# Attention 0 of a two-layer kernel: longer lags between the stages of a software pipeline, and another order of work on three engines

## The diff under test

The lags become 3 (turning), 4 (scores), 5 (normalising, which before was at the scores' lag plus one), 6 (turning the probabilities) and 7 (values). TensorE scores before it turns, and multiplies with the values before it turns the next probabilities. VectorE begins a slot with the maxima and the normalising, both ahead of the bias; the ropes, sums and weights move to other slots. ScalarE takes the exponentials after both copies, and rounds the weights in slot 1 in place of slot 4.

```diff
--- before.py
+++ after.py
@@ -694,7 +694,7 @@
         Q0 = QKT[:, 0, :]
         K0 = QKT[:, 1, :]
 
-        LAG_TURN, LAG_SCORES, LAG_TURN_P, LAG_VALUES = 1, 2, 4, 5
+        LAG_TURN, LAG_SCORES, LAG_NORMALISE, LAG_TURN_P, LAG_VALUES = 3, 4, 5, 6, 7
         B_PJ, B_QK, B_S, B_PT, B_CTX = 0, 2, 3, 5, 6
 
         def lagged(i, t, lag):
@@ -779,18 +779,18 @@
                     for t in range(T):
                         if real(i, H0):
                             project(i, p, t)
+                        h, u = lagged(i, t, LAG_SCORES)
+                        if real(h, H0):
+                            scores(h, 1 - p if t >= LAG_SCORES else p, u)
                         h, u = lagged(i, t, LAG_TURN)
                         if real(h, H0):
                             turn(h, u)
-                        h, u = lagged(i, t, LAG_SCORES)
+                        h, u = lagged(i, t, LAG_VALUES)
                         if real(h, H0):
-                            scores(h, 1 - p if t >= LAG_SCORES else p, u)
+                            values(h, 1 - p if t >= LAG_VALUES else p, u)
                         h, u = lagged(i, t, LAG_TURN_P)
                         if real(h, H0):
                             turn_p(h, u)
-                        h, u = lagged(i, t, LAG_VALUES)
-                        if real(h, H0):
-                            values(h, 1 - p if t >= LAG_VALUES else p, u)
                 step(0, 0)
                 step(1, 1)
                 with pe.Fori(2, H0 - 1, 2) as i:
@@ -862,27 +862,27 @@
 
                 def step(i, p):
                     for t in range(T):
-                        h, u = lagged(i, t, LAG_SCORES + 1)
+                        h, u = lagged(i, t, LAG_SCORES)
+                        if real(h, H0):
+                            maxima(h, u)
+                        h, u = lagged(i, t, LAG_NORMALISE)
                         if real(h, H0):
                             normalise(h, u)
                         if real(i, H0):
                             bias(i, p, t)
+                        if t == 1 and real(i - 1, H0):
+                            rope(i - 1, 1 - p, 0)
+                        if t == 5 and real(i - 1, H0):
+                            rope(i - 1, 1 - p, 1)
+                        if t == 2 and real(i + 1, H0):
+                            lower_weights(i + 1, 1 - p)
+                        if t == 4 and real(i, H0):
+                            square_sums(i, p, 0)
                         if t == 0 and real(i - 1, H0):
-                            rope(i - 1, 1 - p, 0)
-                        if t == 4 and real(i - 1, H0):
-                            rope(i - 1, 1 - p, 1)
-                        h, u = lagged(i, t, LAG_SCORES)
-                        if real(h, H0):
-                            maxima(h, u)
+                            square_sums(i - 1, 1 - p, 1)
                         h, u = lagged(i, t, LAG_VALUES + 1)
                         if u % 4 == 3 and real(h, H0):
                             copy_ctx(h, u // 4)
-                        if t == 4 and real(i, H0):
-                            square_sums(i, p, 0)
-                        if t == 6 and real(i + 1, H0):
-                            lower_weights(i + 1, 1 - p)
-                        if t == 0 and real(i - 1, H0):
-                            square_sums(i - 1, 1 - p, 1)
                 lower_weights(0, 0)
                 step(0, 0)
                 step(1, 1)
@@ -940,16 +940,16 @@
                         h, u = lagged(i, t, LAG_TURN)
                         if real(h, H0):
                             copy_qk(h, u)
+                        if t == 1 and real(i + 1, H0):
+                            upper_weights(i + 1, 1 - p)
+                        h, u = lagged(i, t, LAG_TURN_P)
+                        if real(h, H0):
+                            copy_pt(h, u)
                         h, u = lagged(i, t, LAG_SCORES)
                         if real(h, H0):
                             exps(h, u)
-                        h, u = lagged(i, t, LAG_TURN_P)
-                        if real(h, H0):
-                            copy_pt(h, u)
                         if t == 3 and real(i, H0):
                             square(i, p, 0)
-                        if t == 4 and real(i + 1, H0):
-                            upper_weights(i + 1, 1 - p)
                         if t == 7 and real(i, H0):
                             square(i, p, 1)
                 upper_weights(0, 0)
```

## The program it belongs to

```python
# attention of layer 0 (S=1024, HID=256, NH=16, HD=128, R=16, WIN=128)
q = (hidden_states @ Wq + bq).reshape(B, S, NH, HD).transpose(0, 2, 1, 3)
q = apply_rope(rmsnorm(q, qn_w), pos)
...
cs = jnp.where(cmask, jnp.einsum('bhsd,bcd->bhsc', q, ck) * scale, -1e9)
sink_s = jnp.einsum('bhsd,hd->bhs', q, sink_k) * scale
attn = jax.nn.softmax(jnp.concatenate([cs, sink_s[..., None]], axis=-1), axis=-1)
ctx_c = jnp.einsum('bhsc,bcd->bhsd', attn[..., :C], cv) + attn[..., C:] * sink_v[None, :, None, :]
lk = apply_rope(rmsnorm(heads(hidden_states @ Wlk + blk), kn_w), pos)
lv = heads(hidden_states @ Wlv + blv)
ls = jnp.einsum('bhsd,bhtd->bhst', q, lk) * scale
lattn = jax.nn.softmax(jnp.where(lmask, ls, -1e9), axis=-1)
merged = 0.5 * (ctx_c + jnp.einsum('bhst,bhtd->bhsd', lattn, lv))
out = merged.transpose(0, 2, 1, 3).reshape(B, S, NH * HD) @ Wo + bo
```

## The kernel as it stood

| | |
|---|---|
| median of 3 runs | 1491.9 us (1491.62 to 1492.45) |
| profiled execution | 1487.22 us, span 1485.5 us |
| mean granted clock of TensorE | 0.984 of full |
| busy over the span: TensorE / VectorE / ScalarE / GpSimd | 92% / 68% / 44% / 31% |
| stretch with attention 0 in full flow | about 300 to 650 us |

### Profiler output for the unedited kernel

One profiled execution on the slowest core, in us unless ns is written; L12 is line 12 of the kernel. 1 busy time (PEld: TensorE's weight loads), 2 busy tenths in 40 slices (PEclk: granted clock), 3 DMA queues, 4 the chain that ended last, 5 costly groups with the idle time before them and its releaser, 6 DMA issues. The chain is left out here.

```text
span 1485.5 us, 25181 instructions
## 1 busy us (share of the span) xinstructions
PE 1369.3 (92%) x6899; PEld 1045.8 (70%) x6899; DVE 1004.5 (68%) x2483; ACT 660.3 (44%) x1778; POOL 467.2 (31%) x1097
## 2 busy tenths in 40 slices
PE   4899999799999999998997999999999999999999
PEld 4688887688888888887875555565556555656577
DVE  5566564688888888886346676767676867676511
ACT  2333333355555555555003454545545453645520
POOL 2233130554455445443111223222222323231130
PEclk7899999999999999999999999999999999999999
DMA  6643420100100100000100002010101010101000
GB/s 189 160 135 89 134 58 16 33 17 16 32 16 16 32 16 27 20 0 1 45 4 17 8 8 60 16 32 16 31 15 31 15 31 8 38 8 44 23 22 22
DMA packets 48758, 55.83 MB, mean 38 GB/s; under 512 B 17720, under 2 KB 43408, under 8 KB 48688
## 3 DMA queue, kind: packets, MB, share of 16 engines
q1 hardware_dynamic: 48688, 55.04, 13.1%
HBM read 53.45 MB, written 1.31 MB: 37 GB/s over the span
## 5 line engine op out<-in xcount | busy, mean ns | idle before, releaser
L1688 ACT ACTIVATE PT<-PS 128x512 f32<-128x512 f32 (+3 forms) x384 | 185.2, 490 | 251.3 <-PE PS L1214 248.2
L1247 PE MATMUL PS<-PT,V 128*65 128x512 f32 (+3 forms) x768 | 290.0, 486 | 7.2 <-DVE BIG L1516 3.7
L1212 PE MATMUL PS<-QH,KHL 128*128 128x512 f32 (+3 forms) x384 | 199.0, 519 | 0.0
L1819 POOL TENSOR_SCALAR_AFFINE_SELECT PT<-PT 128x128 f32<-128x128 f32 x256 | 88.3, 352 | 350.1 <-ACT PT L1688 349.4
L1466 DVE CUSTOM_DVE_ANT_0 PS<-PS,MASKW 128x128 f32<-128x128 f32 (+3 forms) x256 | 126.1, 496 | 92.5 <-PE PS L1228 73.6
L1247 PEld LDWEIGHTS PS<-PT,V 128*65 128x65 f32 x768 | 98.4, 137 | 94.2 <-issue 45.7
L1228 PE MATMUL PS<-KHL,QH 128*128 128x512 f32 (+3 forms) x384 | 137.9, 360 | 8.4 <-DVE MN L1466 5.3
L924 ACT ACTIVATE PB<-PS,MX 128x256 f32<-128x256 f32 x128 | 60.8, 475 | 183.7 <-DVE MX L847 183.7
L1214 PE MATMUL PS<-QL,KH 65*128 65x512 f32 (+3 forms) x384 | 133.3, 348 | 0.0
L1807 POOL TENSOR_TENSOR TMP<-RAW,T 128x160 f32<-128x160 f32 x128 | 67.4, 548 | 161.4 <-DVE RAW L1482 97.2
L1470 DVE TENSOR_REDUCE MN<-PS 128x1 f32<-128x512 f32 x128 | 87.5, 683 | 30.8 <-PE PS L1228 30.8
(11 more groups left out here) (243 smaller groups left out, 3334.7 us busy)
## 6 DMA issues: line engine op xcount, KB each, us to landing
WR<-in_w SPq DMA_DIRECT2D x24, 384.0 KB, 3.3
ROWS<-reciprocals SPq DMA_DIRECT2D x32, 256.0 KB, 3.5
BIG<-routing_weights SPq DMA_DIRECT2D x16, 384.0 KB, 5.3
BR<-in_b SPq DMA_DIRECT2D x24, 192.0 KB, 3.3
BIG<-routing_weights SPq DMA_DIRECT2D x16, 256.0 KB, 4.8
BIG<-in_gate_t SPq DMA_DIRECT2D x8, 384.0 KB, 5.8
BIG<-in_up_t SPq DMA_DIRECT2D x8, 384.0 KB, 6.4
BIG<-in_down_t SPq DMA_DIRECT2D x8, 384.0 KB, 6.8
```

The costliest lines, as they stand in the source:

```text
L1212: nc.tensor.matmul(bank, KHL[:, p, j * P:(j + 1) * P], QH[:, hh, first:first + w], start=True, stop=False)
L1247: ins = nc.tensor.matmul(PS[0:HD1 + 1, B_O, first - half * 512:512], V1[:, p, j, :], PT[:, at:at + w], start=(j == 0), stop=end)
L1688: nc.scalar.activation(PT[:, at:at + w], PS[:, B_ST + c % 3, 0:w], ACT.Exp).then_inc(expd, 1)
L1819: g_.affine_select(out=x, in_=x, pattern=[[1, P]], compare_op=ALU.is_ge, fill=zero, base=0, channel_multiplier=-1).then_inc(kept, 1)
```

## Forecast, written ahead of the run

The prediction took a loop between VectorE and ScalarE to set attention 0's 3.37 us slot. Opening it to 3.10 us over 120 slots saves 32 us, less 1 us net at the end: -31 us, 1461 us, range 1450 to 1475.

## Timing with the edit

The kernel now needs 4.0% less time.

The changed kernel takes 1432.97 us (median of 4 runs, 1430.43 to 1434.58) against 1492.18 us for the kernel before: a ratio of 0.9601, 95% interval 0.9584 to 0.9618, or 59 us less. The forecast was 31 us less. The profiled execution of before, at 1487.22 us, lay 5 us under its timed median, so sums over the traces come to 54.7 and not to 59.

A forecast was written before the change was run, and what follows sets the result against it.

The forecast's parts named there:

- The direction: Whole kernel: faster by over 0.2% at 0.93, within 0.2% at 0.03, slower at 0.04.
- no engine was full: Middle of attention 0: TensorE busy 3.08 us and VectorE 2.85 us of each 3.37 us slot.
- a loop of VectorE's normalising, bias and maxima with ScalarE's exponentials: Attention 0: this loop between engines sets the 3.37 us slot; VectorE idles 42.3 us of 320 before its reciprocal.
- the slot would fall to what TensorE needs: Attention 0, with the loop open: 3.04 us for an undisturbed slot, taken as 3.10 us.
- 120 slots: Attention 0, heads 1 to 15 with everything in flight: 120 x (3.37 - 3.10) = 32 us saved.
- The slot after: Attention 0 after the change: 3.10 us, from 3.04 us plus occasional hold-ups by VectorE's slots with ropes or sums.
- The slot before: Middle of attention 0 before the change: 320 us / 95 = 3.37 us a slot.
- The fill: Start of attention 0's pipeline: no term in the sum, which counts about 120 slots of heads 1 to 15.
- The drain: End of attention 0's pipeline: two slots more, some 4 us, mostly given back by faster slots; 1 us net.
- The prediction's strongest way to a slower kernel: Attention 0: VectorE becomes the limit, slots stay 3.37 us, drain adds 4 us, 1496 us; slower had chance 0.04.

## Looking back

### Why the kernel became faster, and why the prediction fell short

**The direction was right, the mechanism only in part.** A slot is the work on one 128-row tile, eight slots a head. The prediction said that no engine was full, that a loop of VectorE's normalising, bias and maxima with ScalarE's exponentials set the slot, and that, once normalising stood behind the maxima, the slot would fall to what TensorE needs. The loop was real: with only the normalising moved behind the maxima, VectorE's wait before its reciprocal (42.3 us of 320) vanished. But the kernel then took 1471.5 us, and a head 25.89 us in place of 27.27, where the whole change reached 23.91. A second ring held the slot: the maxima still stood behind the bias, the exponentials waited for them (99.3 us of 270), and TensorE waited for ScalarE's copy behind the exponentials (14.8 us). With the orders of all three engines changed and the short lags kept, these two waits were 2.1 us and nothing, and a head took 25.44 us, now with 13.3 us of waits of TensorE for the rope. That opening one loop brings the slot down to TensorE's need is the step that failed in the mechanism; the whole change did it, as it opened the others too.

**The main cause.** The time fell by 59 us (54.7 in the traces) because two things come together. The new orders take the exchange between VectorE, ScalarE and TensorE out of the path that each slot had to pass through, and the longer lags take out TensorE's wait for the rope, the rotation of queries and keys. In full flow TensorE went from 45.66 to 50.00 us busy in 50 and VectorE from 42.27 to 48.98, and a head from 27.27 to 23.91 us. The orders alone, with short lags, gave 1464.9 us and 25.44 us a head, and left TensorE 13.3 us in 270, or 1.3 us a head, of waits for the rope. The lags alone gave 1595.4 us and 34.2 us a head: slower by 107 us than the kernel before, which took 1488.3 us beside them. Both together gave 1433.0 us. With VectorE's old order of normalising, bias and maxima put back into the changed kernel it took 1466.6 us, 34 us more. So neither half explains the result, and the lags are worth their 1.5 us a head only on top of the orders.

**Where the size went wrong.** The prediction took 120 slots x (3.37 - 3.10) us = 32 us, and 1 us back at the end, 31 us in all against 59 measured. Four terms were off.

- The slot after, 3.10 us, was the largest miss. It took one full slot of 3.04 us as the least that TensorE needs and put 0.06 us on top for VectorE's long slots. A full slot does take 3.03 us, but three of a head's eight slots are shorter, 2.80 to 2.92 us, as its first tile has no block behind it in scores, turning and values: with VectorE relieved of one operation TensorE needed 23.71 / 8 = 2.96 us. VectorE's unevenness cost 0.2 us a head, nearly all in the slot with the second rope (3.28 us in one head, 3.05 with VectorE relieved). Measured: 23.91 / 8 = 2.99 us, so 120 x 0.11 = 13 us were missed.
- The slot before was 27.27 / 8 = 3.41 us, not 3.37, which came from counting 95 records in a window of 320 us, ends included: 5 us.
- The fill was not in the sum. TensorE's wait for the first rope shrank from 6.06 to 1.79 us, and the first two heads took 33.15 us in place of 41.58: 5 us beyond the gain per slot that was counted for head 1. With the short lags put back the fill took 39.64 us and the wait 5.63 us, so this piece belongs to the lags.
- The drain, feared at 1 us net, came out better: head 15 and the drain fell by 5.0 us, against 3.4 us for eight slots, so it gave 1.6 us and cost nothing.

120 x 0.42 + 5.1 + 1.6, less the 2.4 us by which the stage began later, is the 54.7 us of the traces; the rest of the 59 is that the profiled execution of before lay 5 us under its median.

**The other side.** The prediction's strongest way to a slower kernel was that VectorE, at 2.85 of 3.04 us, would become the limit, with slots at 3.37 us. Half of that is true: VectorE is the limit now, by 0.2 us a head over TensorE, but at 2.99 us a slot, of which it is busy for 2.93 (264.49 of 270 us). With one projection matmul of six left out, a head still took 23.91 us and VectorE waited for nobody; with VectorE's second normalising left out it took 23.71. This is also why the gain stops where it does.

**What it did not see.** The long lags carry a danger of their own. The bias overwrites a buffer that the values of the head two before still read; at a lag of 7 that product is in the same slot of TensorE as the bias. In the changed kernel it stands ahead of turning the probabilities, and needs only what ScalarE copied a slot earlier. With the old orders VectorE waited 46.3 us in 270 for it. And ScalarE's new order, exponentials last, does nothing in full flow (23.91 us a head without it). Without it the kernel took 1445.5 us: the last head and the drain took 8.8 us more, as no projections cover the exchange between ScalarE and TensorE there, and the first results of the next stage came 2.8 us later still, with the granted clock at 0.56 in a window of 10 us. That the orders of TensorE matter by themselves was argued from the waits, not tried, and neither were the new slots of the weights.

### What to carry to other kernels

In a pipeline over several engines the lags and each engine's order of work are one design: follow every semaphore once around, buffers to be overwritten included, and count in which slot, and at which place of it, the step that frees it stands. Size the new slot by the mean over a whole period of the loop, not by one slot, and look at fill and drain apart, as they have waits that full flow doesn't show. When two engines reach their limits within 1% of each other, the next gain needs work taken off both.

### What the hardware showed beside this

VectorE's normalising stretches where GpSimd works. Timeline of the changed kernel, VectorE and then GpSimd; the first two lines are the slot before, with the same operations at their usual length:

```profile
474.61 0.35 DVE L855 TENSOR_SCALAR PB<-PB,RS 128x256 f32<-128x256 f32 x1
474.87 0.25 DVE L856 TENSOR_SCALAR PB<-PB,RS 128x65 f32<-128x65 f32 x1
...
476.16 0.96 DVE L855 TENSOR_SCALAR PB<-PB,RS 128x256 f32<-128x256 f32 x1
477.04 1.03 DVE L856 TENSOR_SCALAR PB<-PB,RS 128x65 f32<-128x65 f32 x1
```

```profile
475.93 2.08 POOL L979 TENSOR_TENSOR RAW<-RAW,NRM 128x512 f32<-128x512 f32 x2
```

The 65-column operation takes 1.03 us and not 0.25 beside GpSimd's pair of 512-column products, and ends as they end (478.07 and 478.01 us). VectorE's maxima and bias, which read PSUM, keep their length: 405 to 426 ns and 542 to 558 ns over all 128 of each. Between 330 and 600 us the mean of L856 rose from 318 to 446 ns with the change, and of GpSimd's small L79 from 200 to 533 ns, which fits more such meetings in the tighter schedule. The Trainium skill, page "SBUF — State Buffer", section "Who interferes with whom", says that VectorE in a two-port mode and GpSimd contend for one pair of ports, and that the one that issues second is blocked until the other is done. The trace agrees with the blocking: the two operations end as GpSimd's pair does, and 1.4 us of VectorE's time go in this slot (0.96 + 1.03 us where the slot before has 0.35 + 0.25), on the engine that now sets the pace. No row shows in which mode VectorE ran the two operations. Whether other places for GpSimd's products would win them back was not tried.
